# Bringing a unit's new states back to rows with the transposing mode

**Trace summary.** How to read it: one execution, slowest core, us unless ns; L and a number is a source line. 1 busy time by engine, 2 the same in 40 slices (tenths; PEclk the granted TensorE clock), 3 DMA queues, 4 the chain that set the end, 5 groups by cost and what they waited for, 6 DMA issues and landing times.

```text
span 340.8 us, 7239 instructions
## 1 busy us (share of the span) xinstructions
PE 329.3 (97%) x2691; PEld 175.9 (52%) x2691; DVE 263.3 (77%) x620; ACT 258.2 (76%) x259; POOL 148.9 (44%) x251
## 2 busy tenths in 40 slices
PE   6999999999999999999999999999899999999995
PEld 5444554445555445555445545654455555555554
DVE  3557668877667776767777878998999999999924
ACT  4667758876776767668576689899998989989900
POOL 5231221343243234224323100138696977978870
PEclk9999999999999999999999999999999999999999
DMA  7999999999999999999999502220020000000003
GB/s 267 389 413 398 369 345 417 363 368 348 353 356 356 344 347 344 343 359 353 344 355 338 209 2 62 64 63 2 1 63 2 0 2 3 0 3 2 0 4 129
DMA packets 13975, 72.26 MB, mean 212 GB/s; under 512 B 2992, under 2 KB 4208, under 8 KB 5744
## 3 DMA queue, kind: packets, MB, share of 16 engines
q1 hardware_dynamic: 13696, 71.69, 57.4%
q10 hardware_dynamic: 240, 0.07, 0.1%
HBM read 68.60 MB, written 1.05 MB: 204 GB/s over the span
## 4 chain that ended last, share of the span: by engine, by line
PE 76%; DVE 13%; ACT 3%; DMA 3%; issue 3%; SPq 1%; POOL 0%; DVEq 0%; ACTq 0%
PE ps L917 76%; DMA tiles<-in_adj 3%; DVE signs L729 3%; DVE signs L724 2%; ACT signs L417 1%; DVE r_t L786 1%; DVE r_t L784 1%; DVE signs L739 1%; DVE nn_t L774 1%; ACT counts L438 1%; DVE tiles L768 1%; DVE nn_t L798 0%; DVE r_t L788 0%; DVE h L739 0%; DVE signs L584 0%
## 5 line engine op out<-in xcount | busy, mean ns | idle before, releaser
L417 ACT ACTIVATE signs<-tiles 128x2048 fp8e4<-128x2048 f32 x64 | 121.9, 1905 | 44.7 <-DVE tiles L670 37.9
L917 PE MATMUL ps<-tiles,h 128*64 128x512 f32 x512 | 122.3, 592 | 1.6 <-DVE tiles L670 1.6
L917 PEld LDWEIGHTS ps<-tiles,h 128*64 128x64 f32 x512 | 42.4, 137 | 43.5 <-issue 36.1
L917 PE MATMUL ps<-signs,low_b 128*64 128x512 fp8e4 (+1 forms) x364 | 60.7, 379 | 0.0
L917 PE MATMUL ps<-signs,rest_f 128*64 128x512 fp8e4 (+1 forms) x364 | 60.7, 379 | 0.0
L333 POOL TENSOR_TENSOR rest_f<-h 128x64 f32<-128x64 f32 x32 | 15.3, 477 | 99.7 <-PE ps L917 84.9
L569 DVE TENSOR_SCALAR signs<-signs 128x1024 uint16<-128x1024 uint16 x61 | 25.8, 424 | 33.8 <-PE ps L917 33.7
L584 DVE TENSOR_TENSOR signs<-room_t,signs 128x1024 uint16<-128x1024 uint16 x61 | 43.7, 717 | 0.0
L471 ACT ACTIVATE signs<-signs,flag_off 128x2048 int16<-128x2048 uint8 x20 | 39.4, 1992 | 3.9 <-PE ps L917 3.7
L917 PE MATMUL ps<-signs,h 128*64 128x512 fp8e4 x256 | 40.0, 380 | 0.4 <-ACT signs L417 0.2
L917 PEld LDWEIGHTS ps<-signs,h 128*64 128x64 bf16 x256 | 17.6, 110 | 35.2 <-issue 32.6
(11 more groups left out here) (147 smaller groups left out, 497.0 us busy)
## 6 DMA issues: line engine op xcount, KB each, us to landing
tiles<-in_adj SPq DMA_DIRECT2D x64, 1024.0 KB, 5.3
tiles<-tiles SPq DMA_DIRECT2D x16, 128.0 KB, 2.3
out<-xs SPq DMA_DIRECT2D x4, 256.0 KB, 2.9
xs<-in_x SPq DMA_DIRECT2D x5, 192.0 KB, 9.4
cell_w<-in_wie SPq DMA_DIRECT2D x2, 48.0 KB, 7.4
cell_w<-in_whe SPq DMA_DIRECT2D x2, 48.0 KB, 7.8
cell_w<-in_whn SPq DMA_DIRECT2D x2, 48.0 KB, 8.1
xs<-in_x SPq DMA_DIRECT2D x1, 64.0 KB, 2.0
```

Source lines behind the costliest of these rows:

```text
L417: act.activation(signs[:, it * (2 * N) + u * TW:it * (2 * N) + (u + 1) * TW].bitcast(FP8), tiles[:, u * TW:(u + 1) * TW], ACT.Sign, accum_ ...
L917: return pe.matmul(dst, lhsT, rhs, start=start, stop=stop, skip_group_check=True)
```

**Starting point.**

| what | value |
|---|---|
| time, median of 3 runs | 343.53 us (343.29 to 345.15) |
| profiled execution: its time, its span | 342.75 us, 340.8 us |
| busy over the span | TensorE 97%, VectorE 77%, ScalarE 76%, GpSimd 44% |
| granted TensorE clock, mean | 0.998 of full |
| 240 to 260 us: TensorE, VectorE busy | 18.44 us, 19.55 us of 20 |
| 260 to 280 us: TensorE, VectorE busy | 20.00 us, 19.69 us of 20 |
| 280 to 300 us: TensorE, VectorE busy | 20.00 us, 18.78 us of 20 |

**Computes.**

```python
def gru_cell(x, h, w_ih, w_hh, b_ih, b_hh):
    ...
    return (1.0 - z) * n + z * h

d_node = jnp.diag(node_adj)
d_edge = jnp.diag(edge_adj)
...
edge_output = gru_cell(node_support, h, w_ih_e, w_hh_e, b_ih_e, b_hh_e)
edge_support = gat(h, A_node, A_edge, W_gat, a_gat)
node_output = gru_cell(edge_support, h, w_ih_n, w_hh_n, b_ih_n, b_hh_n)
return d_edge[:, None] * edge_output + d_node[:, None] * node_output
...
x = x + _L0_gnn_ref(h, adj, adj, ...)
h = jnp.maximum(_layernorm(x, axis=-1), 0.0)
x = x + _L1_gnn_ref(h, adj, L1_gnn_weight, L1_gnn_bias)
```

**Patch.**

`to_rows` no longer multiplies a unit's states by `both`, two stacked identities, which brought them to rows and summed the two cells (64 output columns for each of 4 blocks of 128 rows). It transposes each 128 x 128 block with the transposing mode instead, so that both cells' states lie side by side (128 columns for each block, the whole PSUM bank). `new_rows` scales all 512 columns and adds the two halves to `xs` in two additions. `both` and its building are gone, and the count per unit `GV` rises from 15 to 16.

```diff
-GV, GA, GP = 15, 3, 13
+GV, GA, GP = 16, 3, 13
...
-        A_rows = ps[:, Q + 3, 0:W2].rearrange("p (a c f) -> p a c f", a=2, f=F)
-        rows_t = nn_t[:, 0:W2].rearrange("p (a c f) -> p a c f", a=2, f=F)
+        A_rows = ps[:, Q + 3, :].rearrange("p (s n) -> p s n", n=P)
+        rows_t = nn_t[:, :].rearrange("p (s n) -> p s n", n=P)
...
-            pool.affine_select(out=both[:, :], in_=both[:, :], compare_op=ALU.not_equal, fill=1.0, base=0,
-                               pattern=[[-1, F]], channel_multiplier=1).then_inc(both_step, 1)
-            pool.wait_ge(both_step, 1)
-            pool.affine_select(out=both[:, :], in_=both[:, :], compare_op=ALU.not_equal, fill=1.0, base=-F,
-                               pattern=[[-1, F]], channel_multiplier=1).then_inc(consts, 1)
...
             def new_rows(u):
                 dve.wait_ge(rows_out, u + 1)
-                scale = rows_of(u, diag[:, :].rearrange("p (s f) -> p s f", f=1)).to_broadcast((P, 2, 2, F))
-                x1 = rows_of(u, xs)
+                scale = diag[:, 4 * u:4 * u + 4, None].to_broadcast((P, 4, P))
+                x1 = xs[:, 4 * u:4 * u + 4, :]
                 dve.tensor_tensor(rows_t, A_rows, scale, ALU.mult).then_inc(gru_v, 1)
                 dve.wait_ge(gru_v, u * GV + 6)
-                dve.tensor_tensor(x1, x1, rows_t, ALU.add).then_inc(gru_v, 1)
+                dve.tensor_tensor(x1, x1, rows_t[:, :, 0:F], ALU.add).then_inc(gru_v, 1)
                 dve.wait_ge(gru_v, u * GV + 7)
+                dve.tensor_tensor(x1, x1, rows_t[:, :, F:P], ALU.add).then_inc(gru_v, 1)
+                dve.wait_ge(gru_v, u * GV + 8)
...
             def to_rows(u):

                 pe.wait_ge(gru_v, u * GV + 5)
                 for n in range(4):
-                    last = mm(ps[:, Q + 3, n * F:(n + 1) * F], dd_t[:, n * P:(n + 1) * P], both[:, :], True, True)
+                    at = (n % 2 * 2 + n // 2) * P
+                    last = pe.matmul(ps[:, Q + 3, at:at + P], dd_t[:, n * P:(n + 1) * P], ident[:, :], start=True, stop=True,
+                                     is_transpose=True, skip_group_check=True)
                 last.then_inc(rows_out, 1)
```

More of the change, by code:

```diff
@@ L81, in fast_layers @@
         cell_w = sb("cell_w", [P, 4 * G], F32)
-        both = sb("both", [P, F], F32)
         cell_b = sb("cell_b", [P, 8], F32)
@@ L145, in fast_layers @@
         exps = stat[:, 0:2, :]
-        names = """score_rows score_rows_out last_marked last_stripped both_step diag_loaded w_loaded cell_w_loaded bias_loaded consts bias_step
+        names = """score_rows score_rows_out last_marked last_stripped diag_loaded w_loaded cell_w_loaded bias_loaded consts bias_step
             room_clear prep rstd_step h_ready own_step small_w small_w_out signs_kept
@@ L153, in fast_layers @@
             first_norm first_normed""".split()
-        (score_rows, score_rows_out, last_marked, last_stripped, both_step, diag_loaded, w_loaded, cell_w_loaded, bias_loaded, consts, bias_step, room_clear, prep,
+        (score_rows, score_rows_out, last_marked, last_stripped, diag_loaded, w_loaded, cell_w_loaded, bias_loaded, consts, bias_step, room_clear, prep,
          rstd_step, h_ready, own_step, small_w, small_w_out, signs_kept, masks_used, tiles_used, staged, moved,
@@ L162, in fast_layers @@
         tile_loaded = [sem(f"tile_loaded{u}") for u in range(RING)]
-        N_CONST = 20
+        N_CONST = 18
         BY_VECTOR = (0, UNITS - 1)
@@ L291, in _ @@
             for ap, value in ((warm_t[:, :].bitcast(F32), 1.0), (eps_4, EPS), (half_4, -0.5), (scale_4, SCALE), (c_neg, -1.0), (ident[:, :], 1.0),
-                              (later[:, :], -1.0), (both[:, :], 0.0), (ones[:, :], 1.0), (offdiag[:, :], 1.0),
+                              (later[:, :], -1.0), (ones[:, :], 1.0), (offdiag[:, :], 1.0),
                               (full_room[:, :], float(REACH)),
@@ L297, in _ @@
                 pool.memset(ap, value).then_inc(consts, 1)
-            pool.wait_ge(consts, N_CONST - 4)
+            pool.wait_ge(consts, N_CONST - 3)
             pool.affine_select(out=ident[:, :], in_=ident[:, :], compare_op=ALU.is_equal, fill=0.0, base=0,
                                pattern=[[-1, P]], channel_multiplier=1).then_inc(consts, 1)
-            pool.affine_select(out=both[:, :], in_=both[:, :], compare_op=ALU.not_equal, fill=1.0, base=0,
-                               pattern=[[-1, F]], channel_multiplier=1).then_inc(both_step, 1)
-            pool.wait_ge(both_step, 1)
-            pool.affine_select(out=both[:, :], in_=both[:, :], compare_op=ALU.not_equal, fill=1.0, base=-F,
-                               pattern=[[-1, F]], channel_multiplier=1).then_inc(consts, 1)
             pool.affine_select(out=offdiag[:, :], in_=offdiag[:, :], compare_op=ALU.not_equal, fill=0.0, base=0,
@@ L788, in states @@
                 dve.tensor_tensor(dd, dd, nn, ALU.add).then_inc(gru_v, 1)
-            def rows_of(u, t):
-                return t[:, 4 * u:4 * u + 4].rearrange("p (c a) f -> p a c f", a=2)
             def new_rows(u):
                 dve.wait_ge(rows_out, u + 1)
-                scale = rows_of(u, diag[:, :].rearrange("p (s f) -> p s f", f=1)).to_broadcast((P, 2, 2, F))
-                x1 = rows_of(u, xs)
+                scale = diag[:, 4 * u:4 * u + 4, None].to_broadcast((P, 4, P))
+                x1 = xs[:, 4 * u:4 * u + 4, :]
                 dve.tensor_tensor(rows_t, A_rows, scale, ALU.mult).then_inc(gru_v, 1)
                 dve.wait_ge(gru_v, u * GV + 6)
-                dve.tensor_tensor(x1, x1, rows_t, ALU.add).then_inc(gru_v, 1)
+                dve.tensor_tensor(x1, x1, rows_t[:, :, 0:F], ALU.add).then_inc(gru_v, 1)
                 dve.wait_ge(gru_v, u * GV + 7)
+                dve.tensor_tensor(x1, x1, rows_t[:, :, F:P], ALU.add).then_inc(gru_v, 1)
+                dve.wait_ge(gru_v, u * GV + 8)
                 if u:
@@ L808, in new_rows @@
                     for n in (2 * pair, 2 * pair + 1):
-                        dve.wait_ge(gru_v, u * GV + 8 + n + 2 * pair)
+                        dve.wait_ge(gru_v, u * GV + 9 + n + 2 * pair)
                         dve.bn_aggr(mean_var[:, n, :], moments[:, n, :]).then_inc(gru_v, 1)
@@ L816, in first_centred @@
                 at, own = unit_slots(u)[0], 4 * (u % 2)
-                dve.wait_ge(gru_v, u * GV + 11)
+                dve.wait_ge(gru_v, u * GV + 12)
                 dve.tensor_scalar(rs_t[:, 0:2], mean_var[:, 0:2, 1], EPS, None, ALU.add).then_inc(first_norm, 1)
```

**Outcome.** Run time stayed within half a per cent, up by 0.32%.

| what | value |
|---|---|
| before, median of 20 runs | 344.36 us (342.47 to 345.15) |
| changed, median of 20 runs | 345.39 us (344.37 to 346.03) |
| ratio, 95% interval | 1.0032 (1.0021 to 1.0044), about +1.1 us (0.7 to 1.5) |
| profiled execution of the changed kernel: its time, its span | 344.7 us, 342.8 us |

The pages of the kernel before (first) and of the changed one, busy us (share of the span) and instructions. TensorE (PE) lost 1.2 us of busy time and VectorE (DVE) gained 4.8 us.

The account below looks back on a forecast made before the run. VectorE bounds the chain up to 258.5 us, TensorE from there. TensorE's 1.8 us gain against a handover 1.5 us later is called a draw; with 1 us of new waits, about +0.7 us: 344.2 us, range 342.2 to 346.2.

Parts of the forecast that it names:

- TensorE's gain: Transposes in place of passes through `both`: 0.59 us against 1.04, 0.45 us a unit, 1.8 us over units 4 to 7.
- VectorE's price: Scaling 512 columns instead of 256, 0.43 to 0.69 us, plus a second addition of 0.44 us: 0.7 us a unit.
- The handover: VectorE to TensorE at unit 3's scaling: 1.5 us later, at most 2.4, as earlier gates shorten a wait around 232 us.
- Behind the handover VectorE paces the units: From 260 us VectorE becomes the slower engine: its unit grows to about 14.1 us, TensorE's shrinks to about 13.7 us.
- The new waits: Behind the handover `hidden` waits for the scaling; gates ahead hide only some 1.5 us of lateness: 1 us added.
- The constants that go: At the kernel's start, dropping them gains nothing, since the first products wait for a transfer.
- The sum: Whole kernel: about +0.7 us, predicted time 344.2 us; chance 0.27 for slower, 0.63 for within 0.5%.
- the opposite outcome: VectorE's slack holds, the handover moves only 0.5 us, TensorE keeps 1.8 us: 342.2 us; chance of faster 0.1.

**Why the prediction was right.**

The main cause: VectorE's additional work, 0.7 us in each of 8 units, takes back more than the shorter transposes give TensorE. The units fall into two stretches. Up to the scaling of unit 3, at 258.5 us in the kernel before, the chain of waits runs through VectorE; there it hands over to TensorE, which sets the time from then on. Two things add up:

- Ahead of this handover VectorE's additional work is on the path. With only this work put into the old kernel the handover came 1.64 us later, and the kernel took about 2.2 us more than before (ratio 1.0063).
- Behind it TensorE could have gained 1.79 us: with only TensorE's transposes, and VectorE's work kept at its old amount (so that the node cell's states are left out), the kernel took about 2.0 us less (0.9943). In the whole change only 0.55 us of this came through, because VectorE, lengthened at the same time, now sets the pace there.

Together the kernel took 1.1 us more (1.0032, interval 1.0021 to 1.0044). Had TensorE's whole gain come through, about 0.2 us (2.2 - 2.0) would have been left; the rest is gain that was lost behind the handover.

Step by step:

- **TensorE's gain, forecast at 0.45 us a unit and 1.8 us behind the handover.** Right as TensorE's own gain. Four transposes held the engine 0.59 us against 1.04, and with VectorE's work as before the stretch from the handover at unit 3 to the last addition shrank by 1.79 us. The Trainium skill, in "Perfetto Trace Analysis" under "Transposes", advises the transposing mode over a standard matmul for a logical transpose. The trace agrees as far as TensorE goes: 0.59 us against 1.04. But the matmul here also added the two cells, and that sum went to VectorE.
- **VectorE's price, forecast at 0.7 us a unit.** Right: the scaling went from 0.42 to 0.68 us, and a second addition of 0.42 us came with some 0.04 us of issue.
- **The handover, forecast 1.5 us later, not 2.4, because a wait near 232 us absorbs part.** Right in size: 1.26 us in the trace of the change, which had 0.2 to 0.3 us of help from a half-clock stretch of TensorE ahead of the units, and 1.64 us in a trace without that stretch, of VectorE's additional work alone. Units 0 and 2 added 0.7 us each, unit 1 nothing, since its wait of 0.78 us was used up. The reason given, that TensorE delivers the gates earlier, did not hold: counted from the start of the units it began them at the same 21.43 us, and VectorE came to them later. With the change on units 0 to 3 alone the kernel was about 1.6 us slower than before (ratio 1.0047, interval 1.0027 to 1.0066).
- **Behind the handover VectorE paces the units at about 14.1 us, TensorE would need about 13.7.** Right: 14.05 us from scaling to scaling. TensorE's unit took 14.27 us before, and 13.82 us with its transposes alone, so 0.23 us a unit went to waiting for VectorE.
- **The new waits, forecast at 1 us and placed at `hidden`, the product that writes the bank which the scaling reads and so waits for the scaling.** The size was nearly right, 1.79 - 0.55 = 1.24 us, but the place was wrong, so that the size came out is in part luck. TensorE broke off at the first products of a unit, which wait for GpSimd's norm of its rows, some 0.17 us in each of three units, and about 0.25 us twice more near the end, once behind an expansion of weights by VectorE and once behind the norm of the last unit; 1.0 us in all, and the rest of the 1.24 us lies in delays of 0.03 us and less. VectorE's lateness reaches TensorE through a third engine: moments late, norm late, products late. That these waits are the norm is read from the program and from the times, which fit to 0.05 us; no run moved the norm by itself. `hidden` stayed covered by the gates ahead of it: its stretch of 48 products took 2.86 us against 2.82 before. With the change on units 4 to 7 alone the same kind of breaks took half of the gain in the trace, and the kernel took about 0.6 us less, which its interval does not tell from no difference (ratio 0.9982, interval 0.9963 to 1.0002).
- **The constants that go, forecast at nothing.** Nothing stands out: near the end of the first layer TensorE began the same set of products at 197.99 us in the trace of the change and at 198.12 us before, while in the traces of three more kernels that build the constants it began them anywhere from 197.72 to 199.02 us.
- **The sum, +0.7 us.** The traces give +0.71 us from the start of the units on, or about 0.9 to 1.0 with the help of the half-clock stretch taken out; the timed difference is 1.1 us, 0.7 to 1.5. The absolute forecast of 344.2 us stood on a median of three runs, 343.53 us; twenty runs gave 344.36 for the same kernel, and 345.39 for the changed one. The range of 4 us held the opposite outcome as well, 342.2 us, so what bears the account out is the pieces and not that the time fell inside.

The 2.0 us between the spans of the two traces are not the effect. 1.1 us of them arise ahead of the units, where TensorE was granted half its clock for some 3.4 us in the one trace and not in the other, so that eight products took 3.27 us and not 1.94. The trace of the kernel with TensorE's part alone had that stretch as well, and this kernel was the fastest of all; the trace with VectorE's part alone did not have it, and that kernel was among the slowest. Nor does the stretch come with the change, to judge by the mean granted clock of the timed runs: it was 0.995 in the traces with the stretch and 0.998 or more in those without, and it was 0.994 or less in 20 of 23 runs of the kernel before and 0.995 or less in 19 of 20 of the changed one.

**What to carry to other kernels.**

A sum that a matmul does on the side is dear when it is moved to an engine that paces the stretch. Ask for each stretch which engine sets the pace, before and after the change: here VectorE did ahead of unit 3 and TensorE behind it, until the change lengthened VectorE's unit to 14.05 us and shortened TensorE's to 13.82. Before two traces are compared by their ends, set them on one footing with a mark ahead of the change. And follow a late engine through all who read its results: here the wait came out at the norm, on a third engine, not at the buffer that the two engines share.

**What the runs showed of the hardware.**

A pass of `both` with 64 columns cost TensorE nearly as much as a transpose of 128: 1.04 / 8 = 0.13 us against 0.59 / 4 = 0.15. The loads of weights were 186 to 192 ns for the former and 138 to 143 for the latter, both 128 x 128 f32, and the trace has two records for each f32 product and one for each transpose. So in these rows the gain goes with half as many passes, not with fewer columns.

TensorE was granted 0.50 of its full clock, 1.2 of 2.4 GHz, for about 3.4 us shortly ahead of the units in three traces: of the change (from about 203.8 us), of TensorE's part alone (203.4) and of the change on units 0 to 3 (204.9). The other three had the full clock there. In the trace of the change TensorE had waited 0.84 us for ScalarE 2 us earlier, but the kernel before and TensorE's part alone both waited 0.36 us for ScalarE's counts, and only the second had the stretch. Eight f32 products took 3.27 us with it and 1.94 without. To judge by the mean granted clock (0.995 or less), most runs had such a stretch, whatever the kernel, and those of the kernel before that had it ran about 1 us longer in the median (343.9 us of 20 against 343.1 of 3). What decides whether an execution has it was not tried.
